# Values as weights and probabilities streamed in a two-layer transformer kernel: row sums and spread reciprocals on VectorE, last scores moved

**Trace summary.** How to read it: one execution, slowest core, us unless ns; L and a number is a source line. 1 busy time by engine, 2 the same in 40 slices (tenths; PEclk the granted TensorE clock), 3 DMA queues, 4 the chain that set the end, 5 groups by cost and what they waited for, 6 DMA issues and landing times.

```text
span 867.8 us, 19919 instructions
## 1 busy us (share of the span) xinstructions
PE 845.8 (97%) x7572; PEld 743.1 (86%) x7572; DVE 614.3 (71%) x1606; ACT 509.6 (59%) x980; POOL 375.5 (43%) x404
## 2 busy tenths in 40 slices
PE   7989999999999999999998999999999999999998
PEld 6768988888898888988888788898988989898987
DVE  6867786868778587776868858587676768767550
ACT  4547457483754748466483674837567483755733
POOL 4614618174371816439064370713416161341624
PEclk9999999999999999999999999999999999999999
DMA  9401040300303021030400301001010100100000
GB/s 314 111 25 26 2 134 2 96 3 2 98 2 98 2 56 44 2 98 2 125 1 2 101 2 52 2 23 31 2 52 2 53 2 16 39 2 25 2 26 24
DMA packets 32974, 36.86 MB, mean 42 GB/s; under 512 B 2224, under 2 KB 30640, under 8 KB 32880
## 3 DMA queue, kind: packets, MB, share of 16 engines
q1 hardware_dynamic: 32880, 35.60, 14.1%
HBM read 27.08 MB, written 8.52 MB: 41 GB/s over the span
## 4 chain that ended last, share of the span: by engine, by line
PE 86%; DVE 7%; issue 3%; ACT 2%; POOL 1%; DMA 0%; POOLq 0%; DVEq 0%; SPq 0%; ACTq 0%
PE bank_l L499 17%; PE bank_l L355 9%; PE bank_t L355 8%; PE bank_o L355 7%; PE bank_o L443 7%; PE bank_s L412 6%; PE bank_o L454 6%; PE bank_t L425 6%; PE bank_s L355 5%; PE bank_l L479 4%; PE bank_s L407 2%; PE bank_o L448 2%; PE bank_s L341 2%; PE bank_l L484 2%; PE bank_l L341 2%
## 5 line engine op out<-in xcount | busy, mean ns | idle before, releaser
L1141 POOL TENSOR_TENSOR hid_lo<-hid_full,hid_hi 128x512 fp32r<-128x512 f32 x128 | 163.1, 1300 | 74.6 <-ACT hid_hi L985 73.6
L499 PE MATMUL bank_l<-w_hi,hid_hi 128*128 128x256 f32 x480 | 148.4, 309 | 0.0
L499 PE MATMUL bank_l<-w_hi,hid_lo 128*128 128x256 f32 x480 | 134.5, 280 | 0.0
L499 PE MATMUL bank_l<-w_lo,hid_hi 128*128 128x256 f32 x480 | 134.4, 280 | 0.0
L748 DVE TENSOR_REDUCE row_max<-bank_s 128x8 f32<-128x512 f32 x128 | 87.8, 686 | 42.1 <-PE bank_s L412 41.7
L957 ACT ACTIVATE probsT<-bank_t 128x512 f32<-128x512 f32 x128 | 69.7, 599 | 69.8 <-PE bank_t L425 69.8
L952 ACT ACTIVATE probs<-probs 128x512 f32<-128x512 f32 x128 | 75.8, 632 | 46.1 <-DVE probs L751 46.0
L757 DVE RECIPROCAL recip<-bank_o 128x8 f32<-128x8 f32 x128 | 26.2, 205 | 104.1 <-PE bank_o L443 103.8
L1104 POOL TENSOR_TENSOR rstd_m<-ve_m,half_neg 128x3 f32<-128x3 f32 (+1 forms) x32 | 23.3, 728 | 176.2 <-DVE ve_m L651 176.2
L499 PEld LDWEIGHTS bank_l<-w_hi,hid_hi 128*128 128x128 f32 x480 | 92.1, 192 | 1.7
L751 DVE TENSOR_TENSOR probs<-bank_s,row_max 128x512 f32<-128x512 f32 x128 | 88.5, 692 | 4.4
(11 more groups left out here) (153 smaller groups left out, 1999.8 us busy)
## 6 DMA issues: line engine op xcount, KB each, us to landing
x_in<-in_x SPq DMA_DIRECT2D x8, 512.0 KB, 6.6
gate_a<-gate_table SPq DMA_DIRECT2D x16, 256.0 KB, 4.3
gate_m<-gate_table SPq DMA_DIRECT2D x16, 256.0 KB, 5.2
between_layers<-x_attn SPq DMA_DIRECT2D x8, 512.0 KB, 5.8
x_in<-between_layers SPq DMA_DIRECT2D x8, 512.0 KB, 4.9
out<-x_attn SPq DMA_DIRECT2D x7, 512.0 KB, 3.2
stage<-in_w SPq DMA_DIRECT2D x2, 1024.0 KB, 10.5
early<-in_wada SPq DMA_DIRECT2D x1, 1024.0 KB, 8.1
```

The costliest lines, as they stand in the source:

```text
L499: mm = pe.matmul(bank[:, 0:D], hid[x][:, c, t * P:(t + 1) * P], w2[w][:, c, :], start=(c == x == w == 0), stop=(c == MC - 1 and x == 1))
L1141: pool.tensor_tensor(hid[1][:, c, :], hid_full[:, c % 4, :], hid[0][:, c, :].bitcast(F32), ALU.subtract).then_inc(hid_lo_done, 1)
```

**Starting point.**

| what | value |
|---|---|
| time, median of three runs | 870.82 us (869.14 to 873.81) |
| profiled execution: its own time, its span | 869.75 us, 867.8 us |
| TensorE busy; weight loads | 845.8 us (97%); 743.1 us (86%) |
| VectorE busy | 614.3 us (71%) |
| ScalarE busy; GpSimd busy | 509.6 us (59%); 375.5 us (43%) |
| chain that ended last | PE 86%, DVE 7%, issue 3%, ACT 2%, POOL 1% |
| granted TensorE clock, mean | 0.992 |

**Computes.**

```python
scores = einsum('bhqd,bhkd->bhqk', q, k) * scale      # causal mask, or padding mask
attn = softmax(scores, axis=-1)
out = einsum('bhqk,bhkd->bhqd', attn, v)
x = x + gate * (out @ Wproj + bproj)                  # no gate in layer 1
h = gelu(xm @ W1 + b1)
x = x + gate_m * (h @ W2 + b2)
```

**Patch.**

`pv` now handles two sequences per call with the values as weights (32 columns, one of four quarters of the output's partitions) and the probabilities streamed (64 columns); the result has the features on the partitions, so it is no longer transposed. The columns of ones are gone. VectorE sums the rows of the unnormalised probabilities, takes the reciprocals, copies them out over 16 features each (`wide`), TensorE transposes that, ScalarE copies it to SBUF (`spread`), and VectorE multiplies the product by it straight into `attnT`. The probabilities have six buffers instead of four. In TensorE's queue the fourth group of scores stands right behind the first projection; in VectorE's queue its two shifts move likewise, and ScalarE's order follows.

```diff
-VW = 2 * HD + 2
+VW = 2 * HD
-        probs = sb("probs", [P, 4, H // 2 * S])
+        probs = sb("probs", [P, 6, H // 2 * S])
+        attn_num, recipT = bank_o[1][:, 0:D], bank_o[0][:, D:2 * D]
...
+            def spread_recips(n, t):
+                wait(pe, wide_ready, NT * n + t + 1)
+                wait(pe, spread_ready, NT * n + t)
...
+                for s in range(2):
+                    mm = pe.transpose(recipT[:, s * P:(s + 1) * P], wide[:, s * H // 2:(s + 1) * H // 2, :].rearrange("p h d -> p (h d)"), ident[:, :])
+                mm.then_inc(spread_done, 1)
+
+            def pv(n, t):
+                wait(pe, probsT_ready, BS * n + 2 * t + 2)
+                wait(pe, attnT_ready, NT * n + t)
...
+                for s in range(2):
                     for a in range(2):
-                        mm = pe.matmul(bank_o[s % 2][a * S:(a + 1) * S, pp * VW:(pp + 1) * VW], probsT[:, pp % 2, (s % 2 * KT + pp // 2) * P + a * S:(s % 2 * KT + pp // 2) * P + (a + 1) * S], vals[:, s, pp, a, :], start=True, stop=True)
+                        for pp in range(PP):
+                            to, at = a * P + s * S, (s * KT + pp // 2) * P + a * S
+                            mm = pe.matmul(attn_num[pp * VW:(pp + 1) * VW, to:to + S], vals[:, 2 * t + s, pp, a, :], probsT[:, pp % 2, at:at + S], start=True, stop=True)
                 mm.then_inc(pv_done, 1)
-            def attn_transpose(n, s):
-                wait(pe, attn_n_ready, BS * n + s + 1)
-                pe.transpose(bank_o[s % 2][:, OT0:OT0 + P], attn_n[:, s % 2, :, :, :].rearrange("p a e d -> p (a e d)"), ident[:, :]).then_inc(attn_nT_done, 1)
...
-                both(pv, 0)
+                pv(n, 0)
+                spread_recips(n, 0)
                 scores(n, l, b, 2)
-                both(attn_transpose, 0)
...
                 project(n, l, 0)
+                scores(n, l, b, 3)
...
-                both(pv, 1)
-                scores(n, l, b, 3)
-                both(attn_transpose, 1)
+                pv(n, 1)
+                spread_recips(n, 1)
...
+            def row_sums(n, g):
+                for x in (2 * g, 2 * g + 1):
+                    wait(dve, probs_ready, BS * n + x + 1)
+                    dve.tensor_reduce(sums[:, g % 2, :, x % 2, :], probs_of(n, x).rearrange("p (x e k) -> p x e k", e=2, k=S), AX.X, ALU.add).then_inc(sums_done, 1)
+
+            def recips(n, g):
...
+                dve.reciprocal(recip[:, :], sums[:, g % 2, :, :, :].rearrange("p x u e -> p (x u e)")).then_inc(recip_ready, 1)
...
+                dve.tensor_copy(wide[:, :, :], recip[:, :].unsqueeze(2).to_broadcast([P, H, HD])).then_inc(wide_ready, 1)
+
+            def divide(n, t):
+                wait(dve, spread_ready, NT * n + t + 1)
+                wait(dve, pv_done, NT * n + t + 1)
+                num = attn_num.rearrange("p (a q) -> p a q", a=KT)
+                dve.tensor_tensor(attnT[:, :, t * P:(t + 1) * P], num, spread[:, :, :], ALU.mult).then_inc(attnT_ready, 1)
...
+                row_sums(n, 0)
                 shift(n, 2)
                 shift(n, 3)
+                recips(n, 0)
                 for g in range(1, BS // 2 + 1):
...
-                    divide(n, 2 * g - 2)
-                    divide(n, 2 * g - 1)
-                    if g < BS // 2 - 1:
-                        shift(n, 2 * g + 2)
-                    if g < BS // 2 - 1:
-                        shift(n, 2 * g + 3)
+                    divide(n, g - 1)
+                    if g == 1:
+                        shift(n, 4)
+                        shift(n, 5)
+                    if g == 2:
+                        row_sums(n, 2)
+                    if g in (2, 3):
+                        recips(n, g)
...
                     tile_stats_m(n, g - 1)
+                    if g == 1:
+                        shift(n, 6)
+                        shift(n, 7)
+                        row_sums(n, 1)
+                        recips(n, 1)
+                    if g == 2:
+                        row_sums(n, 3)
                     afterwards(g)
```

More of the change, by code:

```diff
@@ L41 @@
 PP = H // 4
-VW = 2 * HD + 2
-OT0 = 384
+VW = 2 * HD
 PARTS = (range(0, NT - 1), range(NT - 1, NT))
@@ L129, in build @@
         vals = sb("vals", [P, BS, PP, 2, VW])
-        probs = sb("probs", [P, 4, H // 2 * S])
+        probs = sb("probs", [P, 6, H // 2 * S])
         probsT = sb("probsT", [P, 2, H // 2 * S])
         row_max = sb("row_max", [P, 2, H // 2])
-        recip = sb("recip", [P, 2, PP, 2])
-        attn_n = sb("attn_n", [P, 2, PP, 2, HD])
+        sums = sb("sums", [P, 2, 2 * KT, 2, 2])
+        recip = sb("recip", [P, H])
+        wide = sb("wide", [P, H, HD])
+        spread = sb("spread", [P, KT, P])
         attnT = sb("attnT", [P, KT, BT])
@@ L200, in build @@
         scores_done, max_done, shifted, probs_ready = sem("scores_done"), sem("max_done"), sem("shifted"), sem("probs_ready")
-        probsT_done, probsT_ready, pv_done, recip_done = sem("probsT_done"), sem("probsT_ready"), sem("pv_done"), sem("recip_done")
-        attn_n_ready, attn_nT_done, attnT_ready = sem("attn_n_ready"), sem("attn_nT_done"), sem("attnT_ready")
+        probsT_done, probsT_ready, pv_done = sem("probsT_done"), sem("probsT_ready"), sem("pv_done")
+        sums_done, recip_ready = sem("sums_done"), sem("recip_ready")
+        wide_ready = sem("wide_ready")
+        spread_done, spread_ready = sem("spread_done"), sem("spread_ready")
+        attnT_ready = sem("attnT_ready")
         proj_done = sem("proj_done")
@@ L218, in up_bank, with probs_of @@
             return bank_o[c - 2] if c in (2, 3) else bank_l[c % 2]
+        def probs_of(n, x):
+            return probs[:, (BS * n + x) % 6, :]
         def down_read(m, tiles):
@@ L424, in probs_transposes @@
                 for i in range(4):
-                    mm = pe.transpose(bank_t[x % 2][:, i * P:(i + 1) * P], probs[:, x % 4, i * P:(i + 1) * P], ident[:, :])
+                    mm = pe.transpose(bank_t[x % 2][:, i * P:(i + 1) * P], probs_of(n, x)[:, i * P:(i + 1) * P], ident[:, :])
                 mm.then_inc(probsT_done, 1)
-            def pv(n, s):
-                if n == 0 and s == 0:
-                    pe.wait_ge(gates_ready, 2)
[L431 to L441, removed]
+            def spread_recips(n, t):
+                wait(pe, wide_ready, NT * n + t + 1)
+                wait(pe, spread_ready, NT * n + t)
+                if t > 0:
+                    wait(pe, *proj_read(n, t))
+                elif n > 0:
+                    wait(pe, *proj_read(n - 1, NT))
+                    wait(pe, gelu_done, MC * (n - 1) + 3)
+                else:
+                    pe.wait_ge(gates_ready, 2)
+                for s in range(2):
+                    mm = pe.transpose(recipT[:, s * P:(s + 1) * P], wide[:, s * H // 2:(s + 1) * H // 2, :].rearrange("p h d -> p (h d)"), ident[:, :])
+                mm.then_inc(spread_done, 1)
@@ L442, in pv @@
+            def pv(n, t):
+                wait(pe, probsT_ready, BS * n + 2 * t + 2)
+                wait(pe, attnT_ready, NT * n + t)
+                if t == 0 and n > 0:
+                    wait(pe, gelu_done, MC * (n - 1) + 4)
+                for s in range(2):
                     for a in range(2):
-                        mm = pe.matmul(bank_o[s % 2][a * S:(a + 1) * S, pp * VW:(pp + 1) * VW], probsT[:, pp % 2, (s % 2 * KT + pp // 2) * P + a * S:(s % 2 * KT + pp // 2) * P + (a + 1) * S], vals[:, s, pp, a, :], start=True, stop=True)
+                        for pp in range(PP):
+                            to, at = a * P + s * S, (s * KT + pp // 2) * P + a * S
+                            mm = pe.matmul(attn_num[pp * VW:(pp + 1) * VW, to:to + S], vals[:, 2 * t + s, pp, a, :], probsT[:, pp % 2, at:at + S], start=True, stop=True)
@@ L444, in pv @@
                 mm.then_inc(pv_done, 1)
-            def attn_transpose(n, s):
-                wait(pe, attn_n_ready, BS * n + s + 1)
-                pe.transpose(bank_o[s % 2][:, OT0:OT0 + P], attn_n[:, s % 2, :, :, :].rearrange("p a e d -> p (a e d)"), ident[:, :]).then_inc(attn_nT_done, 1)
             def project(n, l, t):
                 first_use(wproj_loaded[l])
-                wait(pe, attnT_ready, BS * n + 2 * t + 2)
+                wait(pe, attnT_ready, NT * n + t + 1)
                 for k in range(KT):
@@ L463, in up @@
                 elif c == 3:
-                    wait(pe, attnT_ready, BS * (m + 1))
+                    wait(pe, attnT_ready, NT * (m + 1))
                 else:
@@ L553, in step @@
                         mods_m0_and_gates()
-                        pe.wait_ge(zeroed, 3)
+                        pe.wait_ge(zeroed, 1)
                 if st.mlp:
@@ L604, in step @@
                     down(m, lm, 2, 0, 4)
-                both(pv, 2)
+                pv(n, 2)
+                spread_recips(n, 2)
                 if st.mlp:
[L607 to L610, removed]
+                    down(m, lm, 2, 4, MC)
                 project(n, l, 2)
```

(52 more changed lines are left out.)

**After the run.** The edit saved 1.3% of the run time.

The changed kernel took 860.22 us (median of four, 859.37 to 862.14), the kernel before 872.18 us (869.14 to 873.81) beside it: ratio 0.987, 95% interval 0.9834 to 0.9906, so it is faster by about 1.3%, 11 to 12 us. The profiled execution took 859.45 us with a span of 857.4 us, 10.4 us under the span of before.

The account below looks back on a forecast made before the run. The prediction took TensorE, busy for 97% of the span, to bound the kernel. Its sum was 870.8 - 13 (shorter product) + 8 (new stalls) = 866 us, range 850 to 907.

Parts of the forecast that it names:

- 13 us freed: Upper end of the 10 to 13 us TensorE was to save in the product with the values over 64 tiles.
- 8 us lost: New TensorE waits for VectorE: net 5 us in seven first-layer steps plus 3 us in the first step.
- The sum's first term: Product with the values on TensorE: 0.15 to 0.2 us less a tile, 10 to 13 us in all.
- likeliest case: In the product with the values, column quarters overlap in pairs: 32 x 27 ns = 0.86 us a tile.
- the full overlap: In the product with the values, all column quarters overlap: kernel at about 850 us; no separate chance given.
- The price a column: TensorE streaming cost read from the projection: 0.84 ns a column, so 54 ns for a new record of 64 columns.
- VectorE, about 1.3 us a tile more: Row sums, reciprocal, spread copy and larger product, less two reciprocals and two products: about 1.3 us net on VectorE.
- About 1 us of new stall in each first-layer step: TensorE waits longer for VectorE's sums and spreading: about 1 us in each of seven first-layer steps, net 5 us.
- The first step, 3 us: New stall in the first step, which has no MLP to hide it: 3 us.
- The move fills an idle stretch: Moving the last scores puts their 2.7 us of shifts into VectorE's 4.38 us idle stretch.
- The way to slower: Column quarters do not overlap: each tile costs 0.7 us more, about 915 us; slower overall had chance 0.35.

**Why the prediction was right in sign and small in size.**

The main cause of the gain is the product with the values. A tile, two sequences, has 32 records in both kernels. They took 1.06 us with the probabilities as weights of 64 columns and take 0.58 us with the values as weights of 32 columns in four quarters of the output's partitions; an ordinary step frees 1.9 us, about 28 us over the 15 ordinary steps. More than half of that is lost again in VectorE's queue and in the first step, and 10.4 us of the span are left. The gain also needs the move of the last scores: with them put back at their old place the changed kernel took 888.83 us, more than the kernel before.

The prediction said 866 us, the kernel took 860.22. That they are so close is in part luck, for two errors offset each other: it counted 13 us freed where about 28 were, and 8 us lost where about 18 were.

- **The sum's first term: 0.15 to 0.2 us a tile, 10 to 13 us in all. Too small by more than half.** Its likeliest case was that the quarters overlap in pairs. The trace of after shows four records starting 7 ns apart and a new four every 55 ns. With the same products in an order that leaves neighbours on one quarter, a tile took 1.32 us and the kernel 898.04 us. The prediction had the full overlap as another case, at about 850 us; the overlap came, and the losses below kept the time above that. The Trainium skill, "TensorEngine Tiling (Array Packing)", Key Properties, says that different tiles can load weights and multiply in parallel. By that rule, too, four quarters overlap, and the trace agrees with its 7 ns.
- **The price a column, 0.84 ns, read from the projection. Right for the new stream alone.** It makes 54 ns of 64 columns, and in the order with neighbours on one quarter records of a quarter start 54 to 57 ns apart. With 32 instead of 64 columns streamed a tile of the changed kernel took 0.39 us, so its stream mostly sets it. For the old product the same price would make 29 ns of 34 columns, half of the 58 ns that a pair of records takes there, but that is an accident: with 18 columns streamed instead of 34 the tile of the old kernel still took 1.04 us, and its records still come in pairs 7 ns apart, 58 ns a pair. The same page of the Trainium skill, under Performance Considerations, lists swapping the stationary and the streamed side together with column tiling for short streams. That is this change, and here it was worth 0.48 us a tile.
- **VectorE, about 1.3 us a tile more. Right.** Busy time rose by 88.7 us, 1.39 us a tile. It is paid in time, not only in share: with a constant written in place of the row sums the kernel took 845.81 us.
- **About 1 us of new stall in each first-layer step. Right in size.** Those steps fall by 0.9 us of the 1.9 freed; without the row sums they fall by 1.25 us more. Second-layer steps, which have less gating work on VectorE, lose 0.3 us, which the prediction left out.
- **The first step, 3 us. Too small: 7.3 us.** The prediction counted waits that no MLP hides, and nothing for the clock. TensorE's idle time in this step rose from 6.6 to 12.8 us. The granted clock, on the mean of the step, fell from 0.98 to 0.92; in both kernels it goes down to 0.50 (1.2 GHz) and back, in the changed one before 54 us and in the kernel before only after it. A projection of 0.86 us took 2.03 us in the slow stretch. TensorE was busy for 2.2 to 2.3 us of each 4 us from 42 to 50 us, before the fall, against 2.9 to 3.1 us in the kernel before. So the 7.3 us are about 6 us of waits and 3 us of slower clock, less the 1.9 us of the shorter product (an estimate from the busy and idle times). Without the row sums 2.6 us of the waits went, but the clock was lower still, 0.86, and the step fell by 1.4 us only. What the other waits come from was not separated.
- **The move fills an idle stretch. Right, but it is no term of its own.** Alone, in the kernel before, it changed nothing (869.81 against 870.1 us). With the scores put back the changed kernel took 888.83 us, because 2.7 us of shifts then stand in front of sums and reads that TensorE waits for: its down product waited 26.5 us for VectorE.
- **The way to slower, quarters that do not overlap, 915 us. Not what happened,** but the kernel with the loop over quarters outermost shows that it was real: 898 us, by nothing but the order of the loops. The prediction's own 915 us lay outside its range, which ended at 907.

What stays open is what set the old product's 58 ns a pair. The stream did not, which leaves the loads of 64 columns of weights, but no run changed them alone. The number of columns in all is not enough to explain it: with half of the stream, four records with weights of 32 columns, 128 columns as in the old pair, came every 32 ns.

**What to carry to other kernels.**

Before pricing a swap of weights and stream, look in the trace at how far apart neighbouring records start; a price a column holds only for the form it was read from, and in the new form the order of the loops (neighbours on different quarters of the output) decides between 0.58 and 1.32 us. When work moves from one bound engine to another that already ends waits in some steps, ask in which steps it does, and make room in that queue first: here a move worth nothing alone was worth 28 us beside the sums. A step with nothing to hide behind is to be priced by itself, its clock included.

**What the runs showed of the hardware.**

- Records of the product with 34 streamed columns start in pairs 7 ns apart and cost 58 ns a pair, with 18 columns as well; records on four quarters cost 55 to 56 ns for four with 64 columns and 32 ns with 32, and a tile of them fell from 0.58 to 0.39 us.
- With neighbours in the queue on the same quarter, the starts of 32 records fall into four runs of eight, 54 to 57 ns apart. Each run begins 225 to 255 ns after the one before, so runs overlap by pairs, and the tile took 1.32 us and not 1.7.
- With TensorE busy for 2.2 to 2.3 us of each 4 us from 42 to 50 us, in the first step of the changed kernel, its granted clock then fell from 1.00 (2.4 GHz) to 0.50 (1.2 GHz, from 54 to 56 us) and back, more than once: 0.69 to 0.83 in the windows of 4 us from 50 to 62 us.
